# Starting the shared expert's products before all rows are turned and routed

**Profiler page.** One profiled execution on the slowest core, in us unless ns is written; L12 is line 12 of the kernel. 1 busy time (PEld: TensorE's weight loads), 2 busy tenths in 40 slices (PEclk: granted clock), 3 DMA queues, 4 the chain that ended last, 5 costly groups with the idle time before them and its releaser, 6 DMA issues.

```text
span 807.1 us, 17897 instructions
## 1 busy us (share of the span) xinstructions
PE 742.9 (92%) x5267; PEld 520.5 (64%) x5267; DVE 501.5 (62%) x1864; ACT 410.1 (51%) x1023; POOL 438.9 (54%) x739
## 2 busy tenths in 40 slices
PE   4898989999999999997899999999999999779993
PEld 3787836666677777646375566666566665469993
DVE  4898474342223332333778888998989884567771
ACT  2566342222223232223338778778787778447662
POOL 4411406777582243333437666878787754565553
PEclk9899699999999999998999999999999999859997
DMA  9999998111102423231434433333333402612220
GB/s 251 227 245 202 204 208 204 54 53 52 49 18 73 124 86 100 77 107 47 149 107 122 121 116 97 106 109 107 116 110 106 121 21 94 185 34 67 60 63 14
DMA packets 103629, 88.90 MB, mean 110 GB/s; under 512 B 8269, under 2 KB 93856, under 8 KB 101196
## 3 DMA queue, kind: packets, MB, share of 16 engines
q1 hardware_dynamic: 97132, 76.39, 38.9%
q0 software_dynamic: 5600, 11.16, 4.2%
q10 hardware_dynamic: 816, 0.39, 0.2%
HBM read 45.24 MB, written 42.25 MB: 108 GB/s over the span
## 4 chain that ended last, share of the span: by engine, by line
PE 73%; DVE 14%; issue 5%; POOL 3%; ACT 2%; DMA 1%; DVEq 1%; POOLq 0%; SPq 0%; ACTq 0%
PE bank L1821 10%; PE bank L1822 9%; PE bank L2005 7%; PE bank L1956 7%; PE bank L1984 6%; PE bank L1844 5%; PE bank L1873 4%; PE bank L2090 3%; PE bank L2103 3%; DVE rt L1237 3%; PE bank L1987 2%; PE bank L1897 2%; PE bank L1928 1%; PE bank L2017 1%; PE bank L1884 1%
## 5 line engine op out<-in xcount | busy, mean ns | idle before, releaser
L1561 ACT ACTIVATE arena<-bank 128x512 f32<-128x512 f32 x256 | 151.6, 596 | 36.4 <-PE bank L1984 17.1
L1141 DVE TENSOR_TENSOR arena<-arena,bank 128x320 f32<-128x320 f32 (+1 forms) x112 | 64.0, 572 | 152.4 <-ACT arena L1531 152.3
L1531 ACT ACTIVATE arena<-bank 128x320 f32<-128x320 f32 (+1 forms) x112 | 56.6, 506 | 170.4 <-PE bank L1822 170.4
L1237 DVE CUSTOM_DVE_ANT_0 rt<-bank,alibi 128x256 f32<-128x256 f32 x288 | 109.3, 420 | 16.3 <-PE bank L1956 13.2
L1984 PE MATMUL bank<-arena 105*128 105x256 bf16 x512 | 103.5, 274 | 3.1 <-ACT arena L1561 2.8
L1956 PE MATMUL bank<-arena 96*128 96x256 bf16 (+1 forms) x512 | 99.7, 276 | 6.0 <-DVE arena L1237 4.4
L1821 PE MATMUL bank<-arena 128*128 128x320 f32 (+1 forms) x224 | 98.9, 524 | 2.0 <-DVE arena L1141 2.0
L858 POOL TENSOR_TENSOR arena<-arena 128x234 f32<-128x234 f32 (+2 forms) x192 | 84.0, 474 | 20.3 <-ACT arena L1561 20.3
L1822 PE MATMUL bank<-arena 128*128 128x320 f32 (+1 forms) x224 | 94.8, 505 | 0.0
L734 POOL DMA_INDIRECT xg_rows<-arena,slot x64 | 61.8, 966 | 46.4 <-DVE slot L1099 27.2
L1232 DVE TENSOR_REDUCE arena<-bank 128x2 f32<-128x512 f32 x112 | 76.4, 688 | 15.3 <-PE bank L1956 14.6
(11 more groups left out here) (289 smaller groups left out, 1432.5 us busy)
## 6 DMA issues: line engine op xcount, KB each, us to landing
sorted_rows<-empty_row SPq DMA_DIRECT2D x1, 16896.0 KB, 107.2
arena<-qk_parts SPq DMA_DIRECT2D x60, 192.0 KB
qk_parts<-arena SPq DMA_DIRECT2D x16, 384.0 KB, 2.7
back_rows<-empty_row SPq DMA_DIRECT2D x1, 4096.0 KB, 33.3
arena<-back_rows SPq DMA_DIRECT2D x16, 256.0 KB, 2.7
arena<-in_w SPq DMA_DIRECT2D x2, 2048.0 KB, 11.3
arena<-qk_parts SPq DMA_DIRECT2D x30, 128.0 KB
xg_rows<-empty_row SPq DMA_DIRECT2D x1, 2600.0 KB, 22.0
```

The lines of the kernel that those rows point to most:

```text
L1141: nc.vector.tensor_tensor(out, sil[:, k, 0:out.shape[1]], bank[4 + k][:, 0:out.shape[1]], ALU.mult).then_inc(hid_done, 1)
L1237: last = nc.vector.tensor_tensor_reduce(biased[n % 2 * QT + u], bank[n % 2][:, SEQ * u:SEQ * u + SEQ], alibi[:, h, P * (1 - u):P * (1 - u) ...
L1561: nc.scalar.activation(prT3[:, n % PR].rearrange("p k t -> p (k t)"), bank[2 + n % 2][:], ACT.Exp).then_inc(exp3_done, 1)
```

**Old kernel.**

| what | value |
|---|---|
| median of three runs | 811.6 us (807.75 to 815.43) |
| profiled execution, its own time | 808.85 us |
| span of its profile | 807.1 us |
| TensorE busy | 742.9 us (92%) |
| VectorE busy | 501.5 us (62%) |
| GpSimd busy | 438.9 us (54%) |
| chain that ended last: TensorE | 73% |
| first shared product begins (timeline) | 97.28 us |
| granted clock, 100 to 105 us / 105 us to 220 us | 0.79 / 1.00 of full speed |

**Task.**

```python
x = x + attention0(layernorm(x))
xf = layernorm(x).reshape(4096, 128)
logits = (xf * rsqrt(mean(xf * xf) + eps)) @ router_w.T          # 8 experts
topk_p, topk_i = top_k(softmax(logits), 2)
dispatch = argsort(~sel, stable=True)[:, :640]                   # tokens of each expert, in order
routed = scatter_add(weights * expert(xf[dispatch]))             # 128 -> 512 -> 128, eight experts
shared = silu(xf @ sg) * (xf @ su) @ sd                          # 128 -> 1024 -> 128
x = x + shared + routed
x = x + attention1(layernorm(x))
x = x + moe1(layernorm(x))
```

**Change tried.** The shared products begin as soon as three groups are turned. The turning of group n + 3 stands behind product n, the copy of it behind product n's Silu, and the normalisation of group n + 4 behind product n on VectorE. The router's products stand behind products 5 to 8, two groups at each, and the choice of experts, which stood behind products 0 to 10, stands behind products 9 to 19. Logits go to bank 1 and counts to bank 0, where they were in banks 6 and 7. The tables of the second attention's bias, one at each of products 16 to 31, come two at each of 24 to 31.

```diff
+AHEAD, ROUTED_BY = 3, 8
...
-        for g in range(3, NG):
-            norm4(g)
+        norm4(AHEAD)
...
         def between_products(n):
...
-            if n == 0:
+            if n + AHEAD + 1 < NG:
+                norm4(n + AHEAD + 1)
+            if n == NG - AHEAD - 1:
+                mean_squares()
+                square_gates()
+            if n == ROUTED_BY + 1:
                 route_logits()
-            if n == 1:
+            if n == ROUTED_BY + 2:
                 route_first()
-            if n == 2:
+            if n == ROUTED_BY + 3:
                 highest(rest, rs[3])
-            if n == 3:
+            if n == ROUTED_BY + 4:
                 route_second()
-            if n == 6:
+            if n == ROUTED_BY + 7:
                 totals_upto(count_mm)
-            if n == 7:
+            if n == ROUTED_BY + 8:
                 ranks(rank)
                 route_rank(0)
-            if n == 8:
+            if n == ROUTED_BY + 9:
                 route_rank(1)
                 route_weights()
-            if n == 9:
+            if n == ROUTED_BY + 10:
                 route_slots()
-            if n == 10:
+            if n == ROUTED_BY + 11:
                 gate_norms()
                 dve.wait_ge(alibi_done, 1)
...
-        pipelined(act, keep_xT, NG, 0)
+        for g in range(AHEAD):
+            keep_xT(g)
...
                 silu(8 * g + c, c % 2, GT * P)
-                if isinstance(g, int) and 8 * g + c == 6:
+                if isinstance(g, int) and 8 * g + c + AHEAD < NG:
+                    keep_xT(8 * g + c + AHEAD)
+                if isinstance(g, int) and 8 * g + c == ROUTED_BY + 7:
...
-        turn_rows(0)
-        pe.wait_ge(att_done, QT * (BATCH - 1))
-        for g in range(NG):
-            if g + 1 < NG:
-                turn_rows(g + 1)
-            route(g)
+        for g in range(AHEAD):
+            turn_rows(g)
         pe.wait_ge(att_done, QT * BATCH)
...
+                n = 8 * g + c if isinstance(g, int) else NGM * 8
+                if n + AHEAD < NG:
+                    turn_rows(n + AHEAD)
+                if ROUTED_BY - NG // 2 < n <= ROUTED_BY:
+                    for r in range(2):
+                        route(2 * (n + NG // 2 - 1 - ROUTED_BY) + r)
+                if n == ROUTED_BY:
+                    gate_products()
+                if n == ROUTED_BY + 6:
                     pe.wait_ge(picked, 1)
-                    pe.wait_ge(gate_done, 1)
                     count(count_mm)
```

More of the change, by code:

```diff
@@ L1012, in _, with mean_squares @@
                 norm4(b - BATCH)
-        for g in range(3, NG):
-            norm4(g)
[L1017 to L1020, removed]
+        norm4(AHEAD)
+        def mean_squares():
+            dve.wait_ge(rstd_done, 2 * STATS_PARTS)
+            link(nc.vector.tensor_tensor(ln_tmp[:], mean_var[:, :, 1], rstd[:], ALU.mult))
+            link(nc.vector.tensor_tensor(ln_tmp[:], ln_tmp[:], rstd[:], ALU.mult))
+            nc.vector.tensor_scalar(r_rms, ln_tmp[:], RMS_EPS, None, ALU.add).then_inc(ms_done, 1)
         def highest(values, best, lo=0, n=NT):
@@ L1038, in totals_upto @@
             dve.wait_ge(counted, 1)
-            link(nc.vector.tensor_copy(totals, bank[7][:, 256:512].rearrange("p (t e) -> p t e", e=E0)))
+            link(nc.vector.tensor_copy(totals, bank[0][:, 256:512].rearrange("p (t e) -> p t e", e=E0)))
             for e in range(E0):
@@ L1046, in ranks, with square_gates @@
             link(nc.vector.tensor_tensor(out, upto, totals, ALU.subtract))
[L1047 to L1053, removed]
+            link(nc.vector.tensor_tensor(out, out, bank[0][:, 0:256].rearrange("p (t e) -> p t e", e=E0), ALU.add))
+        def square_gates():
+            dve.wait_ge(w3_in, 128)
+            nc.vector.tensor_copy(bv_cols[:], bv[:].to_broadcast([P, P])).then_inc(bv_done, 1)
+            link(nc.vector.tensor_tensor(wg_all[:], wg_all[:], wg_all[:], ALU.mult))
+            nc.vector.tensor_reduce(inv_norm[:], wg_all[:], AX, ALU.add).then_inc(sq_done, 1)
         logits, rest, rank = rt[0], rt[1], rt[2]
@@ L1060, in route_logits @@
             dve.wait_ge(const_done, 3)
-            link(nc.vector.tensor_tensor(logits, bank[6][:, 0:256].rearrange("p (t e) -> p t e", e=E0),
+            link(nc.vector.tensor_tensor(logits, bank[1][:, 0:256].rearrange("p (t e) -> p t e", e=E0),
                                          r_rms.unsqueeze(2).to_broadcast([P, NT, E0]), ALU.mult))
@@ L1107, in between_products @@
         def between_products(n):
-            if n == 0:
+            if n + AHEAD + 1 < NG:
[4 more added lines that the diff above has]
+            if n == ROUTED_BY + 1:
                 route_logits()
-            if n == 1:
+            if n == ROUTED_BY + 2:
                 route_first()
-            if n == 2:
+            if n == ROUTED_BY + 3:
                 highest(rest, rs[3])
-            if n == 3:
+            if n == ROUTED_BY + 4:
                 route_second()
-            if n == 6:
+            if n == ROUTED_BY + 7:
                 totals_upto(count_mm)
-            if n == 7:
+            if n == ROUTED_BY + 8:
                 ranks(rank)
                 route_rank(0)
-            if n == 8:
+            if n == ROUTED_BY + 9:
                 route_rank(1)
                 route_weights()
-            if n == 9:
+            if n == ROUTED_BY + 10:
                 route_slots()
-            if n == 10:
+            if n == ROUTED_BY + 11:
                 gate_norms()
                 dve.wait_ge(alibi_done, 1)
-            if 16 <= n < 32:
-                h = 31 - n
+            for h in {24 + k: (15 - 2 * k, 14 - 2 * k) for k in range(NH // 2)}.get(n, ()):
                 nc.vector.tensor_scalar(alibi[:, h, :], alibi[:, 0, :], SLOPES[h], MAX_BIAS, ALU.mult, ALU.min)
@@ L1519, in _, with keep_xT @@
         pipelined(act, step, BATCH, 2, 4)
-        def keep_xT(g, p):
+        def keep_xT(g):
             act.wait_ge(tr4_done, g + 1)
-            nc.scalar.activation(xfT[:, bass.ds(GT * P * g, GT * P)], bank[p][:], ACT.Copy).then_inc(xfT_done, 1)
-        pipelined(act, keep_xT, NG, 0)
+            nc.scalar.activation(xfT[:, GT * P * g:GT * P * (g + 1)], bank[g % 2][:], ACT.Copy).then_inc(xfT_done, 1)
+        for g in range(AHEAD):
+            keep_xT(g)
         def silu(n, k, width):
@@ L1535, in shared @@
                 silu(8 * g + c, c % 2, GT * P)
-                if isinstance(g, int) and 8 * g + c == 6:
+                if isinstance(g, int) and 8 * g + c + AHEAD < NG:
+                    keep_xT(8 * g + c + AHEAD)
+                if isinstance(g, int) and 8 * g + c == ROUTED_BY + 7:
                     act.wait_ge(d12_done, 1)
                     nc.scalar.activation(rs[5], rs[4], ACT.Exp).then_inc(e2_done, 1)
-        pipelined(act, shared, NGM, 0)
+        pipelined(act, shared, NGM, 0, 4)
         def routed(s, p):
@@ L1792, in route, with gate_products @@
         def route(g):
-            pe.wait_ge(xfT_done, g + 1)
+            pe.wait_ge(xfT_done, NG)
             for i in range(GT * g, GT * g + GT):
-                last = nc.tensor.matmul(bank[6][:, E0 * i:E0 * i + E0], xfT[:, P * i:P * i + P], w_router, start=True, stop=True)
+                last = nc.tensor.matmul(bank[1][:, E0 * i:E0 * i + E0], xfT[:, P * i:P * i + P], w_router, start=True, stop=True)
             last.then_inc(router_mm, 1)
-        turn_rows(0)
-        pe.wait_ge(att_done, QT * (BATCH - 1))
-        for g in range(NG):
-            if g + 1 < NG:
-                turn_rows(g + 1)
-            route(g)
-        pe.wait_ge(att_done, QT * BATCH)
[L1805 to L1808, removed]
+        for g in range(AHEAD):
+            turn_rows(g)
+        pe.wait_ge(att_done, QT * BATCH)
+        def gate_products():
+            pe.wait_ge(w3_in, 128)
+            pe.wait_ge(bv_done, 1)
+            nc.tensor.matmul(bank[7][:, P:2 * P], bv_cols[:], w_out[:], start=True, stop=True)
+            nc.tensor.matmul(bank[7][:, 0:E1], w_redT[:], wgT[:], start=True, stop=True).then_inc(gate_mm, 1)
         def count(counted):
-            nc.tensor.matmul(bank[7][:, 0:256], upper[:], picked_b.rearrange("p t e -> p (t e)"), start=True, stop=True)
-            nc.tensor.matmul(bank[7][:, 256:512], ones_b[:], picked_b.rearrange("p t e -> p (t e)"),
+            nc.tensor.matmul(bank[0][:, 0:256], upper[:], picked_b.rearrange("p t e -> p (t e)"), start=True, stop=True)
+            nc.tensor.matmul(bank[0][:, 256:512], ones_b[:], picked_b.rearrange("p t e -> p (t e)"),
                              start=True, stop=True).then_inc(counted, 1)
@@ L1830, in shared @@
                             xfT[:, bass.ds(512 * g, 512)])
-                if isinstance(g, int) and g == 0 and c == 5:
+                n = 8 * g + c if isinstance(g, int) else NGM * 8
[7 more added lines that the diff above has]
+                if n == ROUTED_BY + 6:
                     pe.wait_ge(picked, 1)
```

(3 more changed lines are left out.)

**After the run.** Slower: a run takes 0.65% more time than it did.

| what | before | after |
|---|---|---|
| median of 20 runs | 812.59 us | 817.81 us |
| profiled execution, its own time | 808.85 us | 819.45 us |
| span of its profile | 807.1 us | 817.7 us |
| chain that ended last: TensorE / GpSimd | 73% / 3% | 46% / 19% |
| slots written (start of the cast) | 124.66 us | 148.86 us |

The ratio is 1.0065 (95% interval 1.0049 to 1.008): the change made the kernel slower by 5.2 us. The two profiled executions lie further apart than the medians, 10.6 us against 5.2: that of before was 3.7 us under its median, that of the changed kernel 1.6 us over its own.

What follows compares the result with a forecast made beforehand. TensorE, almost always busy, would gain about 3 us but idle some 11 us behind GpSimd's sends; routed experts begin about 8 us later, most of it reaching the end, plus perhaps 1 or 2 us of low clock: 820.5 us, range 810 to 828.

Steps and rivals of the forecast that it cites:

- a delay on GpSimd's path: From slots through sends to experts' rows: slots 27 us later, against about 19 us to spare before.
- The larger chance, 0.63: Whole kernel: chance given to slower by over 1%; within 1% had 0.29, faster by over 1% had 0.08.
- Slots near 152 us, rows near 238 us, idle time of some 11 us: Before the routed experts: slots 27 us later, sends 81 and load 5 us, so TensorE idles some 11 us.
- The sum over the products up to product 18: TensorE from 86 us: shared products, turnings, router products and 4 us for gate products, counts and waits reach about 149 us.
- the estimate of router products, waits and counts: Within the sum to product 18: 8 to 9.7 us of router products, 4 us for gate products, counts and waits.
- The sends keep their pace: GpSimd behind the slots: sends still take 81 us, with the rows there 5 us later, at 238 us.
- TensorE could begin at 227 us: End of the shared products: TensorE could start the routed experts at 227 us, before the rows arrive at 238 us.
- Most of the delay reaches the end: Routed experts begin about 8 us later; they and the second attention follow on TensorE, so most reaches the end.
- A low clock behind the idle time adds 1 or 2 us: TensorE after its wait for the rows: a low clock may add 1 or 2 us.
- The change gives TensorE about 3 us: Before and early in the shared products: removed idle time, low clock and waits on VectorE give about 3 us.

**Why the prediction was nearly right, and which of its terms were off.**

The forecast was 820.5 us, slower, by a delay on GpSimd's path. The kernel took 817.81 us, 5.2 us more than before (0.65%), and the cause is the one that was named. The larger chance, 0.63, had been given to a slowdown of over 1%, which did not come.

The main cause: the choice of experts moved from products 0 to 10 to products 9 to 19, so the slots are written at 148.9 us and not at 124.7, 24.2 us later. Behind the slots stand 64 sends of GpSimd at an unchanged pace, 81 us, and the load of the experts' rows; from the slots to the rows it takes 86.2 us. That chain had 18.9 us to spare (rows there at 211.3 us by GpSimd's first instruction on them, asked for by TensorE at 230.2 us). The rows now come 23.8 us later, near 235.0 us, and TensorE could take them 3.6 us sooner, at 226.6 us: 18.9 - 23.8 - 3.6 = -8.5 us, and the trace shows TensorE idle for 8.4 us until the DMA lands. TensorE then restarts at a granted clock of 0.50, which costs 3.3 us more.

The early start does not lengthen the wait: the products that set the slots and those that set TensorE's need of the rows stand in one sequence and move together. Between the slots and that need there were 105.5 us before and 77.8 us after, and also 77.8 us where the choice alone was moved.

With the late choice alone, moved into the kernel before, the time rose by 1.45%. In the changed kernel with all router products behind product 5 and the choice three products earlier, and so the slots 7 us earlier, it fell 0.36% under the kernel before; with half of the sends, the slots as late as ever and the second expert left out, it fell 0.96% under it.

Step by step:

- *Slots near 152 us, rows near 238 us, idle time of some 11 us.* Measured 148.9, 235.0 and 8.4 us. The sum over the products up to product 18, the last ahead of the slots, held to 3 us (145.9 us where it gave 149); the estimate of router products, waits and counts was the part that was too large (the router products took 7.4 us where 8 to 9.7 stood in the sum). So the idle time was forecast 2.6 us too long.
- *The sends keep their pace.* They did: 81.1 us against 81.0.
- *TensorE could begin at 227 us.* It was done with the shared products near 226.6 us.
- *Most of the delay reaches the end.* It did: in the two traces all of it, 8.1 us, stands at the first score product of the second attention. Behind that the spans part by 2.5 us more, for which no run gives a cause.
- *A low clock behind the idle time adds 1 or 2 us.* It was 3.3 us in the trace. With eight more products in the wait, whose result nothing reads, the clock stayed at 1.00 and the kernel took 813.92 us, 3.9 us under the changed one. This term was 1 or 2 us too small, which hid part of the error in the others.
- *The change gives TensorE about 3 us.* This is the term that was furthest off: with the idle time too long by 2.6 us and the low clock too small, it makes the difference between the 8.9 us that were forecast and the 5.2 measured. In the one trace of before that was at hand, the clock in the turning and routing stage was down from about 92 us, and against that trace the gain is 3.7 us. In another execution it was down through the whole stage, and the gain is 10.7 us. The medians imply 6.5 us by subtraction (5.2 - 8.4 - 3.3 = -6.5), if the later stages take equally long; the late choice alone cost 11.8 us, 6.6 more than the whole change.

The granted clock was 0.50, the lower of its two levels (1.2 of 2.4 GHz), over 230 to 240 us, in which the wait of 8.4 us ends, and 0.98 over the ten microseconds before. The Trainium skill, "TensorE: Matmul & The Clock Gate", section "Loop structure matters more than you think", sketches such a case: a wait of TensorE for a DMA, 8 us there, after which the matmul runs at the half clock. The trace agrees.

From the start of the last send to the landing of its bytes the chain of waits gives 2.28 us. The Trainium skill, "DMA: Bandwidth & Descriptors", section "Anatomy of one DMA — SWDGE (gpsimd) path", puts the fixed cost of a DMA issued by GpSimd at about 2.0 us, most of it the confirmation that the last byte has landed. The trace agrees to 0.3 us.

**What to carry to other kernels.**

Before work is moved ahead of a choice, follow what the choice feeds on the slower engines, to the instruction that finally asks for it, and count how much time there is to spare: here 105.5 us lay between the slots and TensorE's need of the rows, the sends and the load take some 86, and the move left 77.8. An engine that is busy throughout hides such a path: here the chain that ended last did not list the sends among its costliest lines before the change. Where a stage's clock changes from one execution to the next, one profile gives only one of the possible gains; a second profile of the same kernel shows how far they lie apart.

**What the runs showed of the hardware.**

The same instructions of the kernel before, turning and routing, ran at a granted clock that was low for different stretches in two executions (0.83 and 0.62 over 80 to 90 us, 0.59 and 0.50 over 90 to 100 us): 64 router products took 9.7 us in one and 13.9 us in the other, and the first shared product began 6.3 us apart. Placed 16 records at a time between shared products of 512 columns they took 7.4 us at a clock of 1.00; in one run behind product 5 they took 10.1 us, and the clock stood at 0.59 over 100 to 110 us although the profile has TensorE busy for 10.00 of them. Why the clock fell there was not tried.
